# Value products of a gated cross-attention layer in three split passes over two batches, and exponentials head by head

### What is the reference?

```python
# x (4, 512, 1024), ctx (4, 64, 1024); 32 query heads, 8 key/value heads of 128
def xattn(query, kv):                       # query = layernorm(x), kv = ctx
    q = (query @ Wq + bq).reshape(B, L, 8, 4, 128)
    k_, v_ = split(kv @ Wkv + bkv, 2)
    scores = einsum('blkgd,bmkd->bkglm', q, k) / sqrt(128)
    attn = softmax(scores)                  # over the 64 keys
    o = einsum('bkglm,bmkd->blkgd', attn, v).reshape(B, L, 4096)
    return o @ Wo + bo
x = x + tanh(g_xattn) * xattn(layernorm(x), ctx)
x = x + tanh(g_ffn) * ffn(layernorm(x))     # silu(x W1) * (x W2), then W3
```

### Which lines change?

Value products: a turn was one batch and a pair of heads, two plain fp32 matmuls of 64 stationary columns. It is now one head and a pair of batches, one product of 128 stationary columns in three passes. For it the values (8 groups) and Wo (64 units of 128x512) are split in high parts by ScalarE and low parts by VectorE. Half of the value turns (batches 0 and 1) are read out by two copies of 64 partitions each. The first 16 value turns move ahead of step 0, between the key products of the first group. ScalarE copies out all value products but some of the parts without key products; VectorE copies out all woven key products. Staging becomes one ring of seven slots, and the DRAM layouts of M and V' change, so that M is later read in rows of 512 bytes.

Softmax: ScalarE makes the exponentials of each head by itself (eight instructions for one), with the scaled maximum as bias and the sum as second result; VectorE's subtraction of the maximum and its sum go. The buffers of probabilities go from three to two. Four bias additions of the last batch move from GpSimd to VectorE.

```diff
-WEAVE = ((4, 8, 4, 8), (4, 8, 4, 8), (6, 4, 6, 4), (4, 4, 0, 4),
+WEAVE = ((4, 4, 4, 4), (4, 4, 4, 4), (6, 4, 6, 4), (4, 4, 0, 4),
          (6, 4, 4, 4), (6, 4, 4, 4), (4, 4, 4, 4), (4, 4, 0, 4),
          (6, 4, 6, 4), (6, 4, 6, 4), (4, 8, 4, 8), (0, 8, 0, 8))
+FIRST_VALUES = 16
...
-    return [("V", sg, k, half, b) for k in range(KC) for half in range(2) for b in range(BATCH)]
+    return [("V", sg, k, half, u, pair) for k in range(KC) for half in range(2) for u in range(2)
+            for pair in range(PAIRS)]
...
-            parts[n, part] = with_bias(keys[:m]) + values[:v]
+            parts[n, part] = values[:v] + with_bias(keys[:m])
...
+BY_DVE = {turn for part in WOVEN.values() if all(other[0] == "V" for other in part)
+          for turn in part if turn[5] == 1}
...
             def value_product(turn):
-                _, sg, k, half, b = turn
-                unit, g = wo_unit(sg, k, half), value_group(sg, k)
-                if b == 0:
-                    pe.wait_ge(values_in[g % 2], 16 * (g // 2 + 1))
-                    pe.wait_ge(wo_in[unit % W_RING], 16 * (unit // W_RING + 1))
+                _, sg, k, half, u, pair = turn
+                unit, g = wo_unit(sg, k, half, u), value_group(sg, k)
+                pe.wait_ge(ctx_ready, CTX_PARTS + g + 1)
+                pe.wait_ge(wkv_ready, KVJ + unit)
                 free_bank(turn)
-                for u in range(2):
-                    mm = pe.matmul(on(turn)[u * KEYS:(u + 1) * KEYS, :], values_sb[:, g % 2, b * KEYS:(b + 1) * KEYS],
-                                   wo_ring[:, unit % W_RING, u, :], start=True, stop=True)
-                mm.then_inc(w_ready, 1)
+                both = slice(u, u + 2)
+                three_pass(on(turn)[:, :],
+                           values_hi[:, g % 2, pair, both, :].rearrange("p u m -> p (u m)"),
+                           values_lo[:, g % 2, pair, both, :].rearrange("p u m -> p (u m)"),
+                           wo_hi[unit % WO_RING][:, :], wo_lo[unit % WO_RING][:, :], True, True).then_inc(w_ready, 1)
...
             def value_product_out(turn):
...
+                if pair == 0:
+                    own, other = slice(u * KEYS, (u + 1) * KEYS), slice((1 - u) * KEYS, (2 - u) * KEYS)
+                    if sg >= 1:
+                        act.wait_ge(v_ready, sg * 4)
+                    nc.scalar.activation(v_raw[own, k, half * HALF:(half + 1) * HALF], ps[own, :], ACT.Copy)
+                    nc.scalar.activation(stage[other, :], ps[other, :], ACT.Copy).then_inc(act_turn, 1)
                 else:
...
+                    nc.scalar.activation(stage[:, :], ps[:, :], ACT.Copy).then_inc(act_turn, 1)
...
+            def split_wo_hi(unit):
...
+                nc.scalar.activation(wo_hi[unit % WO_RING][:, :], wo_raw[unit % WO_RING][:, :], ACT.Copy)\
+                    .then_inc(wkv_hi_ready, 1)
...
             def exponentials(n):
                 act.wait_ge(shifted, n + 1)
-                nc.scalar.activation(probs[:, n % 3, :], probs[:, n % 3, :], ACT.Exp, scale=SCALE).then_inc(exped, 1)
+                for h in range(SH):
+                    head = probs[:, n % 2, h * KEYS:(h + 1) * KEYS]
+                    done = nc.scalar.activation(head, head, ACT.Exp, bias=row_max[:, n % 2, h:h + 1], scale=SCALE,
+                                                accum_out=row_sum[:, n % 2, h:h + 1])
+                done.then_inc(exped, 1)
...
+            def split_wo_lo(unit):
+                s = unit % WO_RING
+                dve.wait_ge(wkv_hi_ready, KVJ + unit)
+                nc.vector.tensor_tensor(wo_lo[s][:, :], wo_raw[s][:, :], wo_hi[s][:, :].bitcast(F32), ALU.subtract)\
+                    .then_inc(wkv_ready, 1)
...
             def softmax_start(n):
...
-                nc.vector.tensor_tensor(tile(n), tile(n), spread(row_max[:, n % 2, :]), ALU.subtract)\
+                nc.vector.tensor_scalar(row_max[:, n % 2, :], row_max[:, n % 2, :], -SCALE, None, ALU.mult)\
                     .then_inc(shifted, 1)
 
             def softmax_end(n):
                 dve.wait_ge(exped, n + 1)
-                nc.vector.tensor_reduce(row_sum[:, n % 2, :], tile(n), AX.X, ALU.add).then_inc(summed, 1)
-                dve.wait_ge(summed, n + 1)
                 nc.vector.reciprocal(row_sum[:, n % 2, :], row_sum[:, n % 2, :]).then_inc(inverted, 1)
```

More of the change, by code:

```diff
@@ L58 @@
 WARM_UPS = 24
-W_RING = 2
-V_SLOTS = 5
-M_SLOTS = 3
+WQ_RING = 3
+WO_RING = 4
+SLOTS = 7
 M0_SLOTS = 5
@@ L140, in woven_parts @@
     keys = [turn for sg in range(1, SG) for turn in key_turns(sg)]
-    values = [turn for sg in range(SG) for turn in value_turns(sg)]
+    values = [turn for sg in range(SG) for turn in value_turns(sg)][FIRST_VALUES:]
     parts = {}
@@ L151 @@
 WOVEN = woven_parts()
-FIRST_KEYS = with_bias(key_turns(0))
+FIRST = with_bias(key_turns(0))
+for _n in range(FIRST_VALUES // 4):
+    _after = FIRST.index(("M", 0, SH - FIRST_VALUES // 4 + _n, MC // 2 - 1)) + 1
+    FIRST[_after:_after] = value_turns(0)[4 * _n:4 * _n + 4]
 def token_step(n):
@@ L178, in bank_turns @@
     n = 0
-    for turn in FIRST_KEYS:
+    for turn in FIRST:
         put(turn, n % 5)
         n += 1
-        if turn[0] == "M" and turn[2] % 2 == 1 and turn[3] == MC // 2 - 1:
-            for tokens in token_turns("L1", 0, turn[2] // 2):
+        if turn[0] == "M" and turn[2] < T and turn[3] == MC // 2 - 1:
+            for tokens in token_turns("L1", 0, turn[2]):
                 put(tokens, n % 5)
@@ L204, with stage_places, store_of, wo_units @@
 AT = {turn: n for n, turn in enumerate(TURNS)}
[L205 to L210, removed]
 def by_act(turn):
-    if turn in WOVEN_AT:
-        return WOVEN_AT[turn] % 2 == 0
-    return turn[0] in ("K", "M", "L1", "L2")
+    if turn[0] == "V":
+        return turn not in BY_DVE
+    return turn[0] in ("K", "L1", "L2") or (turn[0] == "M" and turn[1] == 0)
 def by_dve(turn):
-    if turn in WOVEN_AT:
-        return WOVEN_AT[turn] % 2 == 1
+    if turn[0] == "V":
+        return turn in BY_DVE
     return turn[0] in ("C", "M", "L1", "A")
+BY_DVE = {turn for part in WOVEN.values() if all(other[0] == "V" for other in part)
+          for turn in part if turn[5] == 1}
+def stage_places():
+    numbers = {}
+    for turn in FIRST + [turn for n in range(len(WEAVE)) for part in range(2) for turn in WOVEN[n, part]]:
+        if turn[0] == "V" or (turn[0] == "M" and turn[1] >= 1):
+            numbers.setdefault(store_of(turn), len(numbers))
+    return numbers
+def store_of(turn):
+    return turn[:4] if turn[0] == "V" and turn[5] == 0 else turn
+STORE_AT = stage_places()
+def wo_units(turns):
+    out = []
+    for turn in turns:
+        if turn[0] == "V" and turn[5] == 0:
+            out.append(((turn[1] * KC + turn[2]) * 2 + turn[3]) * 2 + turn[4])
+    return out
 ACT_TURN, DVE_TURN = {}, {}
@@ L333, in build @@
         row_sum = small("row_sum", [P, 2, SH])
+        t1_start = top[0]
         t1_sb = small("t1_sb", [P, HC, P])
+        wo_hi = [at(f"wo_hi{s}", [P, HALF], F32R, place)
+                 for s, place in enumerate((158 * KB, 166 * KB, 180 * KB, t1_start))]
         ps_w = [bank("ps_w0"), bank("ps_w1")]
@@ L373, in build @@
         wq0_in = [sem(f"wq0_in{h}") for h in range(SH)]
-        wq_in = [sem(f"wq_in{s}") for s in range(W_RING)]
-        wo_in = [sem(f"wo_in{s}") for s in range(W_RING)]
+        wq_in = [sem(f"wq_in{s}") for s in range(WQ_RING)]
+        wo_in = wkv_in[1:1 + WO_RING]
         sb_stored = sem("sb_stored")
@@ L378, in build @@
         m0_stored = [sem(f"m0_stored{s}") for s in range(M0_SLOTS)]
-        m_stored = [sem(f"m_stored{s}") for s in range(M_SLOTS)]
-        v_stored = [sem(f"v_stored{s}") for s in range(V_SLOTS)]
+        stage_stored = [sem(f"stage_stored{s}") for s in range(SLOTS)]
         m_in = sem("m_in")
@@ L479, in wait_all, with wq_unit, wo_unit, next_values @@
                     eng.wait_ge(counted, max(taken))
-        def m_store(sg, h, c2):
+        def wq_unit(sg, h, c2):
             return ((sg - 1) * SH + h) * 2 + c2 // 2
[L485 to L492, removed]
+        WQ_UNITS = (SG - 1) * SH * 2
+        def wo_unit(sg, k, half, u):
+            return ((sg * KC + k) * 2 + half) * 2 + u
+        WO_UNITS = SG * KC * 4
+        def next_values(turn):
+            _, sg, k, half, u, pair = turn
+            g = value_group(sg, k) + 1
+            return g if (k % 2, half, u, pair) == (1, 0, 0, 0) and g < GROUPS else None
+        def loads_of(i):
+            return 1 + i // SG % 2
         def key_group(sg, h):
@@ L527, in resid_number, with wait_stored @@
             return 4 * (blk - 2 * GEN) + r
[L529 to L535, removed]
+        def wait_stored(eng):
+            for s in range(SLOTS):
+                eng.wait_ge(stage_stored[s], 16 * len(range(s, len(STORE_AT), SLOTS)))
         def wait_m0_stored(eng):
@@ L590, in load_wo @@
-            def load_wo(unit):
-                pair, half = divmod(unit, 2)
```

(198 more changed lines are left out.)

206 lines of the change are left out of this document (106 added, 100 removed).

### Where does the old version spend its time?

How to read it: one execution, slowest core, us unless ns; L and a number is a source line. 1 busy time by engine, 2 the same in 40 slices (tenths; PEclk the granted TensorE clock), 3 DMA queues, 4 the chain that set the end, 5 groups by cost and what they waited for, 6 DMA issues and landing times. The chain is left out here.

```text
span 1521.1 us, 18964 instructions
## 1 busy us (share of the span) xinstructions
PE 1505.0 (99%) x7072; PEld 1191.6 (78%) x7072; DVE 1039.5 (68%) x1555; ACT 596.8 (39%) x934; POOL 320.5 (21%) x336
## 2 busy tenths in 40 slices
PE   9999999999999999999999999999999999999999
PEld 9965667666578888888888888888777788888887
DVE  5554555545578866887678877777876776677664
ACT  5643233323334433344333443334533643363221
POOL 1333222222222232022320233200142024200000
PEclk9999999999999999999999999999999999999999
DMA  9768666666643445134451244414355535475443
GB/s 365 278 213 303 202 203 214 211 211 213 220 180 118 159 154 193 60 114 159 164 182 64 110 160 159 132 56 193 111 159 178 208 133 194 140 286 184 166 167 111
DMA packets 102378, 267.19 MB, mean 176 GB/s; under 512 B 11792, under 2 KB 30352, under 8 KB 98448
## 3 DMA queue, kind: packets, MB, share of 16 engines
q1 hardware_dynamic: 57072, 169.50, 32.6%
q0 software_dynamic: 23424, 79.71, 14.8%
q10 hardware_dynamic: 21792, 16.78, 3.4%
HBM read 169.44 MB, written 96.50 MB: 175 GB/s over the span
## 5 line engine op out<-in xcount | busy, mean ns | idle before, releaser
L898 PE MATMUL ps_o<-v_hi,pt_hi 128*128 128x512 f32 x512 | 205.6, 401 | 1.2 <-DVE v_stage L1484 1.2
L898 PE MATMUL ps_s<-m_hi,x_hi 128*128 128x512 f32 x512 | 200.7, 392 | 0.4 <-DVE m_lo L1459 0.4
L900 PE MATMUL ps_o<-v_hi,pt_lo 128*128 128x512 f32 x512 | 200.2, 391 | 0.0
L900 PE MATMUL ps_s<-m_hi,x_lo 128*128 128x512 f32 x512 | 199.6, 390 | 0.0
L899 PE MATMUL ps_o<-v_lo,pt_hi 128*128 128x512 f32 x512 | 199.5, 390 | 0.0
L899 PE MATMUL ps_s<-m_lo,x_hi 128*128 128x512 f32 x512 | 199.3, 389 | 0.0
L1519 DVE TENSOR_TENSOR probs<-ps_s,sbias 128x512 f32<-128x512 f32 x64 | 44.2, 690 | 129.8 <-PE ps_s L900 92.1
L1201 ACT ACTIVATE pt_hi<-ps_t 128x512 fp32r<-128x512 f32 x64 | 38.2, 597 | 239.6 <-PE ps_t L999 239.6
L1583 DVE TENSOR_TENSOR l_lo<-l_raw,l_hi 128x512 fp32r<-128x512 f32 x168 | 131.4, 828 | 1.0 <-ACT l_hi L1210 1.0
L1552 DVE SCALAR_TENSOR_TENSOR acc<-ps_o,tanh_g,acc 128x512 f32<-128x512 f32 x128 | 93.2, 746 | 41.4 <-PE ps_o L900 41.4
L898 PEld LDWEIGHTS ps_s<-m_hi,x_hi 128*128 128x128 f32 x512 | 96.1, 188 | 29.9 <-issue 9.7
(11 more groups left out here) (184 smaller groups left out, 2945.7 us busy)
## 6 DMA issues: line engine op xcount, KB each, us to landing
v_scratch<-v_stage POOLq DMA_DIRECT2D x96, 256.0 KB, 5.8
m_raw<-m_scratch SPq DMA_DIRECT2D x12, 2048.0 KB, 8.6
v_raw<-v_scratch SPq DMA_DIRECT2D x12, 2048.0 KB, 9.6
m_scratch<-m_stage POOLq DMA_DIRECT2D x48, 384.0 KB, 5.6
r_raw<-r_scratch SPq DMA_DIRECT2D x18, 1024.0 KB, 8.8
wo_ring<-wo SPq DMA_DIRECT2D x32, 512.0 KB, 6.5
l_raw<-w SPq DMA_DIRECT2D x64, 256.0 KB, 3.7
wq_ring<-wq_t SPq DMA_DIRECT2D x24, 512.0 KB, 4.4
```

Source lines behind the costliest of these rows:

```text
L898: pe.matmul(ps, w_hi_ap, m_hi_ap, start=first, stop=False, skip_group_check=resumed)
L900: return pe.matmul(ps, w_lo_ap, m_hi_ap, start=False, stop=final, skip_group_check=resumed)
```

### How fast was the old version?

| | |
|---|---|
| median of 3 runs | 1523.86 us (1522.81 to 1525.82) |
| the profiled execution | 1522.93 us, its span 1521.1 us |
| TensorE matmul busy | 1505.0 us (99%), 7072 matmuls |
| VectorE busy | 1039.5 us (68%) |
| ScalarE busy | 596.8 us (39%) |
| GpSimd busy | 320.5 us (21%) |
| granted TensorE clock | 1.00 |

### What did the forecast say?

The prediction took TensorE to bound the woven stretch, busy 49.7 of 50 us. From 1523.9 us it took 27 for shorter value turns and added 6 for stalls: about 1503 us, range 1493 to 1517.

### Did it help?

The kernel needs nearly the same time, 0.31% less.

The changed kernel takes 1519.72 us (median of 15 runs, 1516.88 to 1521.57) against 1523.86 us (15 runs, 1522.42 to 1528.96). The ratio is 0.9969, 95% interval 0.9961 to 0.9977: some 4 us faster, where 1503 us were forecast with a range of 1493 to 1517. Its profiled execution has a span of 1517.2 us (1521.1 before).

A forecast was written before the change was run, and what follows sets the result against it.

The forecast's parts named there:

- A value turn falls from 0.91 to about 0.70 us: TensorE's value turns: three passes cost 0.70 us instead of 0.91, so 128 turns save about 27 us, all on the path.
- Stalls of 6 us: Among the first key products and in the last two steps, ScalarE nearly full and banks free late: 6 us taken off.
- Stalls among the first key products: The part of the 6 us of stalls placed among the first key products, where ScalarE is nearly full; no separate size.
- Key products cover ScalarE's copies in the mixed half steps: Mixed steps: key products cover ScalarE's mean 0.90 us a value turn against TensorE's 0.70, plus 0.6 us per Wo unit.
- VectorE's saved softmax work roughly pays for its low parts: VectorE: the softmax work saved about equals the added work on low parts; no time entered in the sum.
- Exponentials of about 2.2 us a step: ScalarE's softmax: 0.63 us rises to about 2.2 or more a step, hidden in some 11 us; no change from step 12.
- The strongest way to a slower time: Twelve woven steps: ScalarE's queue costs 29 us in halves, 8 at head-group changes; about 1540 us, chance of slower 0.10.

### Why the prediction of 1503 us was wrong: right about TensorE's work, short by 17 us on its stalls

The main cause: the gain on TensorE is there, and more than half of it is given back in the three half steps (in steps 3, 7 and 11) in which TensorE waits among value products that no key products follow. There a value product waits for an output bank whose reader, the accumulation on VectorE, stands behind splits of M and the end of the softmax in VectorE's program. These in turn wait for ScalarE: in step 11 for its splits of Wo, in steps 3 and 7 for its high parts of M, which stand behind the exponentials. TensorE waits 10.3 us in three places (2.0, 2.0 and 6.4 us), and behind two of the waits 22 matmuls run at half clock, which costs 4.4 us more. With the accumulations early in VectorE's order in the three steps, and the last four units of Wo neither loaded nor split (work that the layer needs), the waits and the half clock were gone and the kernel took 1505.1 us instead of 1519.7: 14.7 us, as much as the two together, of the some 23 us between the 27 expected on TensorE and the 4.1 measured.

- **A value turn falls from 0.91 to about 0.70 us, 27 us over 128 turns, all on TensorE's path: right.** The turns start 0.68 us apart. With the accumulations early, the last four units of Wo left out and the softmax put back the kernel took 1501.5 us, 22.4 us under the kernel before.
- **Stalls of 6 us, among the first key products and in the last two woven steps: this step failed.** Stalls, the half clock behind them and the softmax took about 23 us (27 forecast less 4.1 measured). The forecast compared ScalarE's time for copies with TensorE's time for turns, as means. It did not ask, for each bank that a value turn takes, which instruction frees it and what stands ahead of that instruction in its engine's program. That reader was VectorE's accumulation: in step 11 the pair of them had started 1.5 us after the second output before and now starts 7.7 us after it. The accumulations moved ahead alone gave 1510.2 us, the last splits of Wo left out alone 1512.9 us. Steps 3 and 7, which have such a half too, were not thought of.
- **Stalls among the first key products: right in place, and by themselves about 4 us.** TensorE waits 0.8, 1.8 and 1.8 us there (0.4 us before), and is 15.6 us later at the first step of the attention, where 16 more turns at 0.70 us explain 11.2.
- **Key products cover ScalarE's copies in the mixed half steps: right in the main.** Outside the three waits for the accumulation TensorE waits ten times in the woven steps, 0.5 to 1.5 us each and 8.3 us together, against 3.8 us before.
- **VectorE's saved softmax work roughly pays for its low parts: right as a total.** It was busy 1039.5 us before and 1008.2 us after. What counted was where its work stands in its order.
- **The clock was not in the forecast.** After the wait of 6.4 us in step 11 the starts of 14 matmuls of the three-pass products are 0.43 us apart, against 0.23 us, and after that of 2.0 us in step 7 those of 8. The Trainium skill, page "TensorE: Matmul & The Clock Gate", Part 1, section "Wait — 56ns, not 53.3ns?", gives 426.7 ns for 512 columns at the lower clock and 215.7 ns at the higher; the trace agrees with the first (0.43 us) and has somewhat more for the second (0.23 us). The stalls in steps 7 and 11 were thus paid for once more behind them, with 22 x 0.20, about 4.4 us.
- **Exponentials of about 2.2 us a step, hidden in 11 us of room, no change from step 12 on: wrong in size and in effect.** Eight of them start 0.33 us apart, 2.7 us, as each is followed by a read of its accumulator (188 ns). The nearest row had been a copy of 128 columns without bias or sum (0.28 us), taken as an upper bound; it was none. The Trainium skill, page "ScalarE: Activation LUTs", section "What ACT_TABLE_LOAD costs", has 280 ns plus 0.833 ns a column for an activation with a bias read from memory, which gives an estimate of 333 ns for 64 columns; the trace agrees with 336 ns. In the kernel before, this softmax alone made it 0.23% slower (0.14 to 0.33%), about 3.5 us; taken out of the changed kernel it gave 6.8 us; some 3.0 us of that are half clock, as only 7 matmuls ran at it instead of 22. At least 1.1 us of the price is plain: at the last of 64 steps nothing is left to hide it.
- **The strongest way to a slower time, about 1540 us, was the right kind of story with the wrong carrier.** It had every half of the twelve woven steps wait 1.2 us, and 0.5 us at every change of head group. The mixed halves cost some 4.5 us more than before and not 29, and no score product waits at a change of head group.

Put together: 14.7 us (waits of the value halves and their half clock) and 3.6 us (softmax, once these are gone) lead from 1519.7 to 1501.5 us, as measured step by step. To the full 27 us some 4.6 us are then missing. In that kernel TensorE waits about 8.5 us longer than before among the first key products and in the mixed halves, and turns at 0.68 us give some 3 us more than forecast, which roughly fits. What is open is where 1 to 2 us of the softmax's price lie: the traces show some 1 us lost between steps 12 and 62 and 1.1 us at the last step.

### What carries over to other kernels?

When a change shortens the work of the engine that bounds a kernel, go through the places where its work is thinnest and ask of each buffer it takes next which instruction frees it, and what that instruction waits for in its own engine's program order; averages of busy time hide it (VectorE stood at 66% and ScalarE at 53% here). Try the order first: moving two VectorE instructions ahead in three steps gave 9.6 us, more than twice what the whole change had brought. Before splitting one wide instruction into eight, take the price of a narrow one from a row with the same operands: eight exponentials of 64 columns with a sum took 2.7 us here, where one of 512 columns without it took 0.63 us.

### What did the runs show of the hardware that was not expected?

- An activation with a sum as second result is two instructions in the trace, 336 and 188 ns; heads of 64 columns start 0.33 us apart, so 512 columns cost 2.7 us in eight pieces against 0.63 us in one without a sum.
- A copy of 64 partitions takes ScalarE as long as one of 128: 589 against 588 ns for 512 columns. Halving a tile by partitions doubled ScalarE's time for reading it out.
- Waits of TensorE of 2.0 us were followed by some 3.4 us at half clock in some places and not in others: in the changed kernel in step 7 and not in step 3, without the last four units of Wo in both. Waits of 1.6 us in the same two steps, with the softmax put back, were followed by none.
